# The last attention with unrepeated keys, a packed key operand and one key tile for four heads

**Profiler page.** One profiled execution on the slowest core, in us unless ns is written; L12 is line 12 of the kernel. 1 busy time (PEld: TensorE's weight loads), 2 busy tenths in 40 slices (PEclk: granted clock), 3 DMA queues, 4 the chain that ended last, 5 costly groups with the idle time before them and its releaser, 6 DMA issues. The chain is left out here.

```text
span 1410.9 us, 15463 instructions; the slowest of 8 cores (1392.9 to 1410.9 us)
## 1 busy us (share of the span) xinstructions
PE 1061.6 (75%) x5042; PEld 517.2 (37%) x5047; DVE 832.8 (59%) x2049; ACT 498.3 (35%) x726; POOL 307.9 (22%) x209
## 2 busy tenths in 40 slices
PE   4855577766675788678449996999459997679987
PEld 2222223224253434344113334767212443333346
DVE  4799898994875627256648944212547882444204
ACT  4734132332203333332115674333313666111233
POOL 0168497990005204201300000000200000200000
PEclk9678699997677879788558997999756999555558
DMA  2446276753000000013420100000530100040000
GB/s 73 120 126 178 76 207 177 219 185 147 1 0 33 1 0 1 1 42 136 129 51 4 33 2 8 0 1 1 212 83 1 36 2 4 0 112 1 1 0 5
DMA packets 27789, 85.09 MB, mean 60 GB/s; under 512 B 6206, under 2 KB 12222, under 8 KB 26654
## 3 DMA queue, kind: packets, MB, share of 16 engines
q1 hardware_dynamic: 27710, 84.12, 20.4%
HBM read 77.54 MB, written 4.52 MB: 58 GB/s over the span
## 5 line engine op out<-in xcount | busy, mean ns | idle before, releaser
L662 DVE TENSOR_TENSOR_SCAN scratch<-psum,scratch 128x1024 f32<-128x1024 f32 x64 | 144.9, 2280 | 2.1 <-POOL scratch L583 1.9
L1453 ACT ACTIVATE scratch<-psum 128x1024 f32<-128x1024 f32 (+1 forms) x96 | 88.4, 953 | 127.8 <-PE psum L1410 82.2
L528 ACT ACTIVATE psum<-weights,small 128x1024 f32<-128x1024 f32 x64 | 71.5, 1118 | 166.2 <-DVE scratch L662 166.2
L405 PE MATMUL psum<-products,constants 128*128 128x512 f32 x176 | 98.8, 693 | 22.3 <-DVE products L670 22.2
L2356 DVE SCALAR_TENSOR_TENSOR x_stream<-psum,expert_weights,x_stream 128x128 f32<-128x128 f32 x192 | 54.1, 344 | 98.1 <-PE psum L2268 86.4
L2268 PEld LDWEIGHTS psum<-weights,scratch 128*128 128x128 f32 x832 | 100.8, 194 | 20.6 <-issue 14.0
L2268 PE MATMUL psum<-weights,scratch 128*128 128x128 f32 x832 | 105.0, 280 | 1.6 <-DVE expert_weights L2189 0.5
L1479 DVE TENSOR_REDUCE small<-psum 128x1 f32<-128x512 f32 x128 | 84.8, 686 | 19.7 <-PE psum L1389 18.6
L1389 PE MATMUL psum<-weights 72*128 72x512 bf16 (+3 forms) x192 | 66.4, 401 | 31.2 <-DMA weights<-q_parts 27.0
L1485 DVE CUSTOM_DVE_ANT_0 scratch<-psum,scratch,small 128x512 bf16<-128x512 f32 (+3 forms) x128 | 67.3, 545 | 37.6 <-PE psum L1389 36.5
L2313 ACT ACTIVATE scratch<-psum,weights 128x512 f32<-128x512 f32 x80 | 55.0, 687 | 88.3 <-PE psum L2253 88.3
(11 more groups left out here) (383 smaller groups left out, 2013.3 us busy)
## 6 DMA issues: line engine op xcount, KB each, us to landing
normed<-bc_rows SPq DMA_DIRECT2D x43, 512.0 KB, 5.0
normed_again<-bc_rows SPq DMA_DIRECT2D x31, 512.0 KB, 5.4
normed_t<-bc_rows SPq DMA_DIRECT2D x10, 512.0 KB, 6.4
weights<-in_retention SPq DMA_DIRECT2D x1, 5066.5 KB, 16.7
weights<-in_gated_layer SPq DMA_DIRECT2D x1, 5036.5 KB, 16.1
weights<-in_wide_experts SPq DMA_DIRECT2D x1, 4193.0 KB, 14.8
k_parts<-scratch SPq DMA_DIRECT2D x18, 128.0 KB, 2.7
weights<-k_parts SPq DMA_DIRECT2D x24, 96.0 KB
```

The lines of the kernel that those rows point to most:

```text
L405: ins = nc.tensor.matmul(c.bank(SUM_BANK + g), c.ident, read[:, dve_before(m) % 2, g * GRP:(g + 1) * GRP], start=False, stop=m % NSTATE == ...
L528: nc.scalar.activation(decay[m % 2], delta[b][:, k, :], ACT.Exp, scale=neg_a[:, k, n:n + 1]).then_inc(s_dec, 1)
L662: nc.vector.tensor_tensor_scan(state[:, m % DEPTH, :], decay[m % 2], inp[:, m % DEPTH, :], 0.0, ALU.mult, ALU.add).then_inc(s_st, 1)
L1453: nc.scalar.activation(room_of(n, t)[:, 2 * pair:2 * pair + 2, 0:w], c.psum[:, first:first + 2, 0:w], ACT.Exp, scale=SCORE_SCALE).then_inc ...
```

**Starting point.**

| what | before |
|---|---|
| median of 3 executions | 1420.68 us (1414.28 to 1422.96) |
| profiled execution: its time, span of its slowest core (core 4) | 1413.05 us, 1410.9 us |
| spans of the 8 cores | 1392.9 to 1410.9 us |
| PE, DVE, ACT, POOL busy | 75%, 59%, 35%, 22% |
| first matmul of the operand stages, on core 4 | 1203.66 us |
| first row matmul of the attention | 1252.69 us |
| last two groups' results | 1350.27 and 1368.27 us |
| granted clock from 1234.9 to 1385.0 us, from 1385.0 to 1411.0 us | 0.50, 0.96 |

**Task.**

```python
NQ, NKV, HD = 16, 4, 8
h = rmsnorm(x, ln1_w)
q = (h @ Wq + bq).reshape(batch, seq, NQ, HD)
k = (h @ Wk + bk).reshape(batch, seq, NKV, HD)
v = (h @ Wv + bv).reshape(batch, seq, NKV, HD)
q = rmsnorm(apply_rope(q, cos, sin), qn_w)
k = rmsnorm(apply_rope(k, cos, sin), kn_w)
rep = NQ // NKV
k = jnp.repeat(k, rep, axis=2)
v = jnp.repeat(v, rep, axis=2)
scores = jnp.einsum('bthd,bshd->bhts', q, k) / np.sqrt(HD)
scores = jnp.where(causal[None, None], scores, -jnp.inf)
attn = jax.nn.softmax(scores, axis=-1)
out = jnp.einsum('bhts,bshd->bthd', attn, v)
...
```

**Patch.** The keys are projected unrepeated: 32 channels, four quarters of the tokens under one another on 128 partitions, so that keys and own queries are both tiles of 128 x 256. One stage makes all operands; the values have 32 channels, the own tokens of the normed input are summed by VectorE from strided views, and each head's mean square is a matmul with a block matrix. In the attention one key operand per group serves the four heads: one matmul covers two heads of a key tile. The mask of a row unit is added by VectorE in the reduction. A list of steps with fixed places (`own_order`) replaces `slots`, and the loads of groups 1 to 3 begin with the attention stage. The functions that are no longer called are deleted. The diff, cut to its core:

```diff
-OWN_UNITS = [(i, h, lo) for h in range(HG) for i in reversed(range(OT)) for lo in range(0, (i + 1) * OWN_SPAN, GRP)]
+KV_HEADS = NGROUPS
+KV_ROWS = KV_HEADS * HD_
+QUARTER = SEQ // SHARE
+OWN_UNITS = [(i, h + x, lo) for h in range(0, HG, 2) for i in reversed(range(OT)) for lo in range(0, (i + 1) * OWN_SPAN, GRP) for x in (0, 1)]
 ORU = len(OWN_UNITS)
+OWN_STORES = 16 * PARTS
+OWN_FIRST = 16 * (2 * PARTS + 1)
+OWN_OTHERS = 16 * NGROUPS * PARTS
+def load_own_keys(eng, g, dram, k_buf, sem):
+    rows = HD_ * PARTS
+    for i in range(PARTS):
+        src = bass.AP(dram.tensor, g * QUARTER, [[HEADS * QUARTER, rows], [KV_HEADS * QUARTER, SHARE], [1, QUARTER]])
+        dst = k_buf[i * rows:(i + 1) * rows, g * SEQ:(g + 1) * SEQ].rearrange("p (b t) -> p b t", b=SHARE)
+        eng.dma_start(dst, src).then_inc(sem, 16)
+def load_own_queries(eng, groups, dram, q_buf, sem):
+    rows, size = HD_ * PARTS, len(groups) * HG * OWN
+    for i in range(PARTS):
+        src = bass.AP(dram.tensor, (i * HEADS + groups[0] * HG) * OWN, [[PARTS * HEADS * OWN, HD_], [0, PARTS], [1, size]])
+        eng.dma_start(q_buf[i * rows:(i + 1) * rows, groups[0] * HG * OWN:groups[0] * HG * OWN + size], src).then_inc(sem, 16)
...
+def own_operands_stage(c, name, w, own, normed_t, copies, own_t, k_q, parts, rest, v_all, q_buf, k_buf):
...
         @block.sync
         def _(sp):
             c.clear(sp)
             for part, sem in enumerate((s_high, s_mid, s_low)):
+                for u, (dram, stored) in enumerate(((c.dram_own_k, c.own_stored[0]), (c.dram_own_q, c.own_stored[1]))):
+                    sp.wait_ge(sem, u + 1)
+                    store_part(sp, dram, part, 0, parts[part][:, u, :]).then_inc(stored, 16)
+            sp.wait_ge(c.own_stored[0], OWN_STORES)
+            load_own_keys(sp, 0, c.dram_own_k, k_buf, c.own_loaded[0])
+        @block.tensor
+        def _(pe):
+            for x, nm in enumerate(("wk", "wk_partner")):
+                for b in range(SHARE):
+                    ins = nc.tensor.matmul(c.bank(1 + x)[KV_ROWS * b:KV_ROWS * (b + 1), 0:W], w[nm], normed_t[:, b * W:(b + 1) * W], start=True, stop=True)
+            ins.then_inc(s_pe, 1)
+            pe.wait_ge(s_own, 1)
+            for x, nm in enumerate(("wq", "wq_partner")):
+                ins = nc.tensor.matmul(c.bank(3 + x)[:, 0:W], w[nm], own_t, start=True, stop=True)
+            ins.then_inc(s_pe, 1)
+            for u in range(2):
+                pe.wait_ge(s_sq, u + 1)
+                nc.tensor.matmul(c.bank(SQUARES[u])[:, 0:W], w["same_head"], sq[:, u, :], start=True, stop=True).then_inc(s_sum, 1)
+            nc.tensor.matmul(c.bank(V_BANK)[:, 0:NTB * KV_ROWS], c.ident[0:1, 0:1].to_broadcast([1, P]), w["bv"].unsqueeze(1).to_broadcast([1, NTB, KV_ROWS]),
+                             start=True, stop=False, skip_group_check=True)
+            for t in range(NTB):
+                ins = nc.tensor.matmul(c.bank(V_BANK)[:, t * KV_ROWS:(t + 1) * KV_ROWS], normed_t[:, t * P:(t + 1) * P], w["wv"],
+                                       start=False, stop=True, skip_group_check=True)
+            ins.then_inc(s_vp, 1)
+            pe.wait_ge(s_rot, 1)
+            for k, (src, _) in enumerate(copies):
+                for t in range(NT):
+                    row, tile = t % SHARE * R, t // SHARE
+                    ins = nc.tensor.matmul(c.bank(PICKED[k])[row:row + R, tile * P:(tile + 1) * P], own["chosen"], src[:, t, :], start=True, stop=True)
+                ins.then_inc(s_pick, 1)
+        @block.gpsimd
+        def _(pool):
+            nc.gpsimd.memset(v_all, 0.0).then_inc(s_clr, 1)
+            pool.wait_ge(s_clr, 1)
+            nc.gpsimd.memset(v_all[:, :, :, HD_:HD_ + 1], 1.0).then_inc(s_clr, 1)
+        @block.scalar
+        def _(act):
+            nc.scalar.activation(c.small[:, 0:1], c.rms_eps[:, 0:1], ACT.Sqrt)
+            for u in range(2):
+                act.wait_ge(s_head, u + 1)
+                nc.scalar.activation(sq[:, u, :], k_q[:, u, :], ACT.Square).then_inc(s_sq, 1)
+            for u in range(2):
+                act.wait_ge(s_sum, u + 1)
+                nc.scalar.activation(std[:, u, :], c.bank(SQUARES[u])[:, 0:W], ACT.Sqrt, scale=1.0 / HD_, bias=c.rms_eps[:, 0:1]).then_inc(s_std, 1)
+            for u in range(2):
+                act.wait_ge(s_done, u + 1)
+                nc.scalar.activation(parts[0][:, u, :], k_q[:, u, :], ACT.Copy).then_inc(s_high, 1)
+            for u in range(2):
+                act.wait_ge(s_rest, u + 1)
+                nc.scalar.activation(parts[1][:, u, :], rest[:, u, :], ACT.Copy).then_inc(s_mid, 1)
+            act.wait_ge(s_clr, 2)
+            act.wait_ge(s_vp, 1)
+            src = c.bank(V_BANK)[:, 0:NTB * KV_ROWS].rearrange("p (j g v) -> p g j v", j=NTB, g=KV_HEADS)
+            nc.scalar.activation(v_all[:, :, :, 0:HD_], src, ACT.Copy)
+            act.wait_ge(c.own_stored[1], OWN_STORES)
+            load_own_queries(act, [0], c.dram_own_q, q_buf, c.own_loaded[0])
+            for k, (_, dst) in enumerate(copies):
+                act.wait_ge(s_pick, k + 1)
+                nc.scalar.activation(flat(dst), c.bank(PICKED[k])[:, 0:OWN], ACT.Copy)
+        @block.vector
+        def _(dve):
+            ch = Chain(dve, s_dve)
+            shared = normed_t.rearrange("p (r s) -> p s r", s=SHARE)
+            ch.link(nc.vector.tensor_scalar(own_t, shared[:, 0, :], own["share"][:, 0:1], None, ALU.mult))
+            for s in range(1, SHARE):
+                ins = nc.vector.scalar_tensor_tensor(out=own_t, in0=shared[:, s, :], scalar=own["share"][:, s:s + 1], in1=own_t, op0=ALU.mult, op1=ALU.add)
+                if s < SHARE - 1:
+                    ch.link(ins)
+            ins.then_inc(s_own, 1)
+            for u in range(2):
+                dve.wait_ge(s_pe, u + 1)
+                for x, out in enumerate((cos_part, sin_part)):
+                    ins = nc.vector.scalar_tensor_tensor(out=out[:, u, :], in0=c.bank(1 + 2 * u + x)[:, 0:W], scalar=w[biases[u][x]], in1=tables[u][x],
+                                                         op0=ALU.add, op1=ALU.mult)
+                ins.then_inc(s_rot, 1)
+                dve.wait_ge(s_rot, u + 1)
+                nc.vector.tensor_tensor(k_q[:, u, :], cos_part[:, u, :], sin_part[:, u, :], ALU.add).then_inc(s_head, 1)
+            for u in range(2):
+                dve.wait_ge(s_std, u + 1)
+                nc.vector.reciprocal(recip[:, u, :], std[:, u, :]).then_inc(s_rec, 1)
+                dve.wait_ge(s_rec, u + 1)
+                nc.vector.scalar_tensor_tensor(out=k_q[:, u, :], in0=k_q[:, u, :], scalar=gains[u], in1=recip[:, u, :],
+                                               op0=ALU.mult, op1=ALU.mult).then_inc(s_done, 1)
+            for u in range(2):
+                dve.wait_ge(s_high, u + 1)
+                nc.vector.tensor_tensor(rest[:, u, :], k_q[:, u, :], parts[0][:, u, :], ALU.subtract).then_inc(s_rest, 1)
+            for u in range(2):
+                dve.wait_ge(s_mid, u + 1)
+                nc.vector.tensor_tensor(parts[2][:, u, :], rest[:, u, :], parts[1][:, u, :], ALU.subtract).then_inc(s_low, 1)
...
+def own_order():
+    lag, pace = 7.3, 1.2
+    items = []
+    for g in range(NGROUPS):
+        end = ORU * (g + 1)
+        keys = end + lag
+        items += [(ORU * g + u, "rows", (g, u)) for u in range(ORU)]
+        items += [(end - 0.5, "maxima", (g,)), (end + 2.2, "turn", (g,))]
+        items += [(keys + pace * j, "key", (g, j)) for j in range(NTB)]
+        items += [(keys + pace * (j + 1.5), "values", (g, j)) for j in range(NTB)]
+        items += [(keys + pace * (NTB + 0.6), "copy", (g,)), (keys + pace * (NTB + 1.7), "finish", (g,))]
+    return [(what, at) for _, what, at in sorted(items, key=lambda x: x[0])]
+def own_attention_stage(c, name, q_buf, k_buf, v_all, tiles, weights, sums_t, small_bf, junk, mask, mask_bf):
...
+        def run(steps):
+            for what, at in order:
+                if what in steps:
+                    steps[what](*at)
         @block.sync
         def _(sp):
             c.clear(sp)
-            load(sp)
+            others = list(range(1, NGROUPS))
+            for g in others:
+                load_own_keys(sp, g, c.dram_own_k, k_buf, c.own_loaded[1])
+            load_own_queries(sp, others, c.dram_own_q, q_buf, c.own_loaded[1])
...
             def rows(g, u):
                 i, h, lo = OWN_UNITS[u]
                 n = ORU * g + u
-                if u == 0:
-                    pe.wait_ge(loaded[g], LOADS_OWN)
+                if u == 0 and g == 0:
+                    pe.wait_ge(c.own_loaded[0], OWN_FIRST)
+                if u == 0 and g == 1:
+                    pe.wait_ge(c.own_loaded[1], OWN_OTHERS)
                 if n >= 2:
                     pe.wait_ge(s_max, n - 1)
-                bank = c.bank(ROW_BANK + n % 2)
-                ins = nc.tensor.matmul(bank, q_bufs[g][0:PROD_ROWS, h * OWN + i * P:h * OWN + (i + 1) * P],
```

(116 more changed lines are left out.)

139 lines of the change are left out of this document (26 added, 113 removed).

**Estimate beforehand.** TensorE was taken to bound the attention where keys and values run, at a granted clock of 0.50. The sum 1420.7 - 29 (operands) - 32 (attention) gave about 1360 us, 8 times in 10 between 1343 and 1380.

**Effect.** The edit saved 4.7% of the run time.

| what | before | after |
|---|---|---|
| median of 4 executions each, one chip | 1418.1 us | 1351.47 us (1350.25 to 1356.44) |
| ratio, 95% interval | | 0.9533 (0.9501 to 0.9565) |
| profiled execution: time, span of the slowest core | 1413.05, 1410.9 us (core 4) | 1351.21, 1349.5 us (core 6) |
| first operand matmul to first row matmul | 49.03 us | 21.45 us |
| first reduction to last reciprocal of the attention, 8 cores | 114.7 us on each | 78.2 to 78.6 us |

The kernel became 66.6 us faster, 4.7%. In the two profiles the operand stages gave 49.03 - 21.45 = 27.6 us (on the other cores they took 48.3 to 50.2 us before and 21.2 to 21.5 us after). From the first row matmul to the last group's result the attention takes 79.4 instead of 115.8 us, 36.4 us less.

What follows compares the result with a forecast made beforehand.

Steps and rivals of the forecast that it cites:

- 29 us in the operand stages: From first operand matmul to first row matmul: 20 us instead of 49, so 29 us saved.
- 32 us in the attention: From the first row matmul through the attention: 84 us instead of 116, so 32 us saved.
- one reason given for the larger one: Attention, groups without row units: half of the 128 small mask matmuls go and key matmuls are halved in number, columns unchanged.
- a chain of 13.5 us on two small tiles: Operands: projection, norm and splitting of two 128x256 tiles in one chain, up to the last store, 13.5 us.
- 6.5 us for store, load and start: Operands, after the chain: 6.5 us, below the old 10.1, since each needs fewer transfers.
- the 10 us estimated for the chain's other links: Operand chain: everything up to the last store besides the two reciprocals of 1.73 us, estimated at 10 us.
- the group of key tiles without row units: Attention: each such group falls from 18 us to 14 us, 56 us in all.
- 20.5 us for the row matmuls: Attention: 48 row matmuls of 512 columns, 0.43 us each at 1.2 GHz, add 20.5 us, without the masks' own.
- The clock of 1.00 that the prediction thought possible in the attention: Attention: if the granted clock comes back up from 0.50, the time falls by up to 15 us more.
- The masked reduction as the danger: Attention: slow on 32 of 48 row units, at 3.8 us each VectorE sets some 150 us; kernel about 1426 us.

**Why the prediction was right, and where its terms were off.**

The prediction was 1360 us with a range of 1343 to 1380; 1351.5 us were measured. It was the sum of two savings, 29 us in the operand stages and 32 us in the attention. The medians differ by 66.6 us and the spans of the two profiles by 61.4 us, against 61 us forecast. Both savings exist near their forecast sizes, but one reason given for the larger one is refuted.

**Main cause.** In the profiles of before and after the attention is 36.4 us shorter and the operand stages are 27.6 us shorter. With the attention put back as before and the new operand stage kept, the attention took 114.8 us, as before (114.7 us). Inside the attention the largest piece is that the key tiles no longer alternate with masks of 32 rows: put back as before (four key matmuls and four such masks a tile), they made the attention 25.6 us longer, 103.9 instead of 78.3 us. With four key matmuls and the new masks of 128 rows behind them it took 78.3 us. Moving the row masks to VectorE gives about 9.0 us and the new order of steps 1.9 us; the three are the 36.5 us between 114.8 and 78.3 us.

**Operands: 49 us were to become 20.** They became 21.45 us. The forecast added up a chain of 13.5 us on two small tiles, with two reciprocals of 1.73 us as its longest links, and 6.5 us for store, load and start. The reciprocals took 1.75 us each, the chain up to the last store 15.0 us and the rest 6.5 us, so the miss of 1.5 us is in the 10 us estimated for the chain's other links. Divided into five stages again, the same small tiles needed 28.3 us, so 20.7 us of the gain come from the smaller work and 6.9 us from the single stage.

**Attention: 116 us were to become 84.** It became 79.4 us. The term that was mis-sized is the group of key tiles without row units, 14 us forecast and 12.5 us measured in place of 18.0 us. The forecast let it fall because half of the small masks go and the key matmuls are halved in number. But the masks stream as many columns as before (64 masks of 64 columns in place of 128 of 32), and the number of key matmuls has no effect: with four a tile and the new masks the attention took the same 78.3 us. What fell away is the weight loads that the masks of 32 rows left uncovered, which nearly doubled a tile's time (1.87 against 0.98 us for equal columns). That a reason by counts came within 1.5 us of the measured group is luck. Four groups at 1.5 us are 6 us; the rest of the attention took 29.4 instead of 27.5 us, with a wait of 4.51 us in it that the prediction did not have.

**Row masks off TensorE.** The prediction left them out of its 20.5 us for the row matmuls. At a clock of 0.50 they are worth about 9.0 us, by two kernels that differ in them and in the order of steps (114.8 - 103.9 us, less 1.9 us for the order). The masks of 128 rows also raise the clock, though: back on TensorE with everything else as changed, the attention took 66 to 69 us on most cores. With the same row masks and the rest of the attention as before, the clock stays at 0.50, so the rise needs the other parts of the change as well; which of them was not separated. In the kernel's time the rise brought nothing that can be told from the changed kernel (1353.1 against 1351.5 us, on different chips; ratios to the kernel before 0.9561 and 0.9533), since the slowest of eight cores sets it and one core's clock rose late. The profiled execution of this kernel on another chip took 1342.2 us, and the only one with the masks added on both engines 1344.9 us; whether there is a gain when the clock rises early on all cores was not settled. The clock of 1.00 that the prediction thought possible in the attention, for up to 15 us less, did not come in the changed kernel.

**The masked reduction as the danger.** The prediction's way to no gain had it at 3.8 us a row unit; it takes 0.69 to 0.75 us plus 0.08 us for reading its result.

**The order.** The prediction did not price it. With the old order the attention took 80.2 instead of 78.3 us.

**Left over.** The first row unit of group 1 waits 4.51 us for loads that are issued only when the attention stage begins. Without that wait the attention might be up to 4.5 us shorter, which was not tried; with the operands made in five stages the wait was 3.52 us on the slowest core and the attention there 77.5 us.

**What to carry to other kernels.**

Where short matmuls alternate with tiny ones on other weights, compare a tile's time with its columns at the granted clock, and see in the trace whether each weight load starts ahead of its matmul; the busy time does not show it. Here the excess was uncovered loads of 32-row masks, and it went away with masks over all 128 rows behind the key matmuls, without fewer columns. Reducing the number of key matmuls is not what helped. Before work is taken off TensorE, look at the granted clock: here, at 0.50 with TensorE busy throughout, added matmuls of 128 rows made the attention shorter on most cores (66 to 69 instead of 78.3 us), but not measurably the kernel, which is timed by its slowest of eight cores.

**What was not expected of the hardware.**

- TensorE busy for 16.82 of 16.82 us, with key operands of 75 rows and row units of 72, kept a granted clock of 0.50. With 32 matmuls of 128 rows by 512 columns added it went to 1.00 in the middle groups; with the same matmuls over 32 rows it stayed at 0.50 (21.20 of 21.20 us busy). Whether the rows filled decide this or the columns in a given time, which uncovered loads lower, was not separated (1024 columns took 1.08 us with a mask of 32 rows and 0.82 us with one of 128). The Trainium skill, page "TensorE: Matmul & The Clock Gate", section "What's actually happening", has the clock set by how busy TensorE has been recently. By the busy time in its records the trace does not agree, since 21.20 of 21.20 us left the clock at 0.50 while 11.61 of 11.90 us were run at 1.00; but those records hide gaps of 0.1 us.
- The rise is not the same on all cores of one execution: in the second run with the row masks back on TensorE, seven cores reached 1.00 before the second group's key tiles and one only within them, and the attention took 66.5 to 69.0 us and 77.7 us.
- A 32-row weight load was not started ahead during a 75-row or 72-row matmul, while a 128-row load was, 0.39 to 0.43 us ahead, both where such matmuls alternate with others and where they stand behind one another. The Trainium skill, page "TensorE: Matmul & The Clock Gate", section "The mechanism", says that a weight load for row groups that do not conflict, or for the background weight buffer, is pulled ahead of running matmuls, and also that loads overlap running matmuls only when the row groups differ. The trace agrees with the first for the 128-row load and not with the second, since that load ran ahead of a matmul on rows 0 to 74, which it covers.
